# A two-mixture metaformer on eight cores: a bank per token tile for the transposed input of each mixture, its rounding shared by two engines, and VectorE's first weight pieces one slot earlier

## The edit

The two transposes at the head of a mixture go to different banks (tile 0 to `bank`, tile 1 to `other`), and each signals for itself. ScalarE rounds tile 0 to `xh`, VectorE rounds tile 1; VectorE then makes `xl` in two instructions of 128 columns. TensorE waits for both parts. VectorE's `wl` pieces 0, 1 and 2 move from the slots behind `kvf`, behind `vbd` and behind `gate_parts` to the slots behind `smp`, behind `kvf` and behind `vbd`.

```diff
-LO_PIECES = dict(samples=0, kv=1, sim=1, norm1=1, resid=2)
+LO_PIECES = dict(samples=1, kv=1, sim=1, norm1=0, resid=2)
...
                 bank, other = ((pA, pB), (pB, pA))[n]
-                turned(bank, 2 * n + 1).then_inc(xT_mm, 1)
+                for t in range(TT):
+                    pe.wait_ge((xn0_done, xn1_done)[t], 2 * n + 2)
+                    transpose((bank, other)[t][:, 0:P], xn[:, t], ident).then_inc(xT_mm, 1)
                 keep_clock(KEEP["input"])
...
-                pe.wait_ge(x_hi, n + 1)
+                pe.wait_ge(x0_hi, n + 1)
+                pe.wait_ge(x1_hi, n + 1)
                 hidden(0)
...
-                act.wait_ge(xT_mm, n + 1)
-                fn(xh[:], bank[:, 0:PIX], ACT.Copy).then_inc(x_hi, 1)
+                act.wait_ge(xT_mm, TT * n + 1)
+                fn(tile(xh, 0), bank[:, 0:P], ACT.Copy).then_inc(x0_hi, 1)
...
-                dve.wait_ge(x_hi, n + 1)
-                tt(xl[:], bank[:, 0:PIX], xh[:].bitcast(F32), ALU.subtract).then_inc(x_lo, 1)
+                dve.wait_ge(xT_mm, TT * n + 2)
+                nc.vector.tensor_copy(tile(xh, 1), other[:, 0:P]).then_inc(x1_hi, 1)
+                dve.wait_ge(x0_hi, n + 1)
+                tt(tile(xl, 0), bank[:, 0:P], tile(xh, 0).bitcast(F32), ALU.subtract)
+                dve.wait_ge(x1_hi, n + 1)
+                tt(tile(xl, 1), other[:, 0:P], tile(xh, 1).bitcast(F32), ALU.subtract).then_inc(x_lo, 1)
```

More of the change, by code:

```diff
@@ L250, in metaformer @@
         tok_mm = (x1t_mm, x2t_mm, x3t_mm)
-        xT_mm, x_hi, x_lo, resid_done = sem("xT_mm"), sem("x_hi"), sem("x_lo"), sem("resid_done")
+        xT_mm, x0_hi, x1_hi, x_lo, resid_done = sem("xT_mm"), sem("x0_hi"), sem("x1_hi"), sem("x_lo"), sem("resid_done")
         gate_mm, shift_done, ex_done, down_done, comb_done = (sem("gate_mm"), sem("shift_done"), sem("ex_done"),
```

## What the kernel has to compute

```python
x = x + conv0(_ln_c(x))                 # deformable attention over 256 pixels, 128 channels
t = _to_tokens(x)                       # 256 tokens x 128
t = t + _L0_ffn_ref(_ln_t(t), ...)      # mixture 0: 8 experts, 128 -> 512 -> 128, top 2 of 8
x = _from_tokens(t, x)
x = x + _L1_conv_ref(_ln_c(x), ...)     # channel attention from max and mean
t = _to_tokens(x)
t = t + _L1_ffn_ref(_ln_t(t), ...)      # mixture 1, the same shape

def _L0_ffn_ref(x, gate_w, w1, b1, w2, b2):
    topk_vals, topk_idx = jax.lax.top_k(x @ gate_w.T, 2)
    comb = zeros.at[rows, topk_idx].add(softmax(topk_vals))
    for e in range(8):
        h = jax.nn.gelu(x @ w1[e].T + b1[e], approximate=False)
        out = out + comb[:, e:e + 1] * (h @ w2[e].T + b2[e])
```

## Baseline

| what | value |
|---|---|
| time, median of 3 (lowest to highest) | 85.75 us (85.75 to 85.81) |
| the profiled execution: its own time, its span | 85.67 us, 83.9 us |
| spans of the cores, granted clock | 83.4 to 83.9 us, 0.996 to 1.0 |
| busy: PE, DVE, ACT, POOL | 76.5, 60.8, 59.8, 52.9 us |
| first matmul of mixture 0 and of mixture 1 (L486) | at 20.72 and 56.17 us |
| last matmul of mixture 1 ends, next DVE instruction (L948) starts | 80.56, 80.58 us |
| `smp` (L800, DVE) starts and ends; `msk` (L804, DVE) starts | 10.24, 10.67; 11.53 us |
| ScalarE's pair of `wh` pieces 0 and 1 (L600) starts, lasts | 10.29, 1.14 us |

### Its profile

The page is one execution under the profiler, slowest core; times in us unless marked ns, Lnnn a source line. Parts: engine busy times, 40 slices in busy tenths (PEclk is TensorE's granted clock), DMA queues, the critical chain, the costliest instruction groups (busy, mean ns, idle before and its releaser), DMA issues.

```text
span 83.9 us, 1678 instructions; the slowest of 8 cores (83.4 to 83.9 us)
## 1 busy us (share of the span) xinstructions
PE 76.5 (91%) x541; PEld 63.4 (76%) x541; DVE 60.8 (72%) x177; ACT 59.8 (71%) x140; POOL 52.9 (63%) x61
## 2 busy tenths in 40 slices
PE   5997988899999999999999987989999999999940
PEld 2355457254999999999998744639999999999930
DVE  1244658877996846669998767547898995999980
ACT  4243998596999999999999035536969987696700
POOL 1030020579949899999967098892049999996300
PEclk9999999999999999999999999999999999999999
DMA  1479999999999999999999972610000382000001
GB/s 20 117 164 300 322 238 334 268 336 252 334 309 299 295 303 332 324 328 340 346 309 311 299 274 98 213 45 0 0 0 8 86 198 99 0 0 0 0 0 63
DMA packets 4920, 15.86 MB, mean 189 GB/s; under 512 B 552, under 2 KB 1200, under 8 KB 4912
## 3 DMA queue, kind: packets, MB, share of 16 engines
q1 hardware_dynamic: 3040, 9.58, 37.9%
q0 software_dynamic: 1584, 5.77, 23.2%
q10 hardware_dynamic: 288, 0.41, 2.1%
HBM read 15.62 MB, written 0.14 MB: 188 GB/s over the span
## 4 chain that ended last, share of the span: by engine, by line
PE 38%; POOL 24%; issue 18%; DVE 12%; DMA 3%; ACT 1%; POOLq 0%; DVEq 0%; ACTq 0%
POOL wl L997 13%; POOL wh L1002 6%; PE pY L516 5%; PE pY L512 5%; PE pY L513 4%; PE pH L453 4%; PE pH L455 4%; PE pH L454 4%; POOL rstd L1007 3%; DMA xt_in<-in_xt 3%; PE pH L342 2%; POOL acc L1022 2%; DVE bns L745 1%; PE pA L368 1%; PE pY L358 1%
## 5 line engine op out<-in xcount | busy, mean ns | idle before, releaser
L997 POOL TENSOR_TENSOR wl<-raw,wh 128x512 fp32r<-128x512 f32 x27 | 34.1, 1283 | 7.1 <-DVE comb L922 4.8
L676 ACT ACTIVATE pH<-pH,par 128x256 f32<-128x256 f32 x60 | 24.1, 452 | 3.4 <-PE pH L455 2.2
L934 DVE TENSOR_TENSOR hl<-pH,hh 128x512 fp32r<-128x512 f32 x30 | 20.4, 688 | 4.9 <-ACT hh L685 4.4
L512 PE MATMUL pY<-hh,wh 128*128 128x256 f32 x64 | 18.3, 286 | 0.0
L516 PE MATMUL pY<-hl,wh 128*128 128x256 f32 x64 | 18.2, 285 | 0.0
L513 PE MATMUL pY<-hh,wl 128*128 128x256 f32 x64 | 17.9, 280 | 0.0
L342 PE MATMUL pH<-idle 128*128 128x512 bf16 x57 | 16.5, 421 | 0.9 <-DVE idle L977 0.9
L453 PE MATMUL pH<-xh,wh 128*128 128x256 f32 x56 | 15.9, 284 | 0.0
L455 PE MATMUL pH<-xl,wh 128*128 128x256 f32 x56 | 15.8, 282 | 0.0
L454 PE MATMUL pH<-xh,wl 128*128 128x256 f32 x56 | 15.8, 282 | 0.0
L685 ACT ACTIVATE hh<-pH 128x512 fp32r<-128x512 f32 x19 | 11.4, 600 | 1.6
(11 more groups left out here) (225 smaller groups left out, 112.2 us busy)
## 6 DMA issues: line engine op xcount, KB each, us to landing
raw<-in_weights SPq DMA_DIRECT2D x16, 512.0 KB, 9.4
wh<-in_weights POOLq DMA_DIRECT2D x11, 512.0 KB, 15.3
cb<-comb_rows SPq DMA_DIRECT2D x2, 384.0 KB, 5.5
par<-in_params ACTq DMA_DIRECT2D x1, 249.5 KB, 5.7
par<-in_params ACTq DMA_DIRECT2D x1, 152.0 KB, 3.0
xt_in<-in_xt SPq DMA_DIRECT2D x1, 128.0 KB, 2.8
x_c<-in_x SPq DMA_DIRECT2D x1, 128.0 KB, 5.6
out<-x_moe SPq DMA_DIRECT2D x1, 128.0 KB, 1.9
```

Of the source, the lines that this page charges most:

```text
L512: mm(y, hi, ring(hh, K)[:, part], start=j == 0, stop=False)
L676: last = fn(one, one, ACT.Gelu, bias=col(f"b1_{n}")[:, t:t + 1])
L934: tt(ring(hl, K), unit, ring(hh, K).bitcast(F32), ALU.subtract).then_inc(lo_done, 1)
L997: tt(w_rows(wl, i), raw_rows(i), w_rows(wh, i).bitcast(F32), ALU.subtract).then_inc(w_lo["pool"], 1)
```

## Expected

The prediction took TensorE's nearly gapless matmuls to bound each mixture, so an earlier first matmul ends it earlier; 0.10 and 0.10 us off and 0.09 on gave a 0.11 us gain, 85.64 us, range 85.38 to 85.88.

## Measured

Change in run time: +0.41%.

| | before | after |
|---|---|---|
| time, median of 12 runs (lowest to highest) | 85.65 us (85.34 to 85.94) | 86.00 us (85.66 to 87.74) |
| ratio after / before, 95% interval | | 1.0041 (1.0024 to 1.0057) |
| the profiled execution: its own time, its span | 85.67 us, 83.9 us | 85.99 us, 84.2 us |
| spans of the cores | 83.4 to 83.9 us | 83.3 to 84.2 us |
| busy: PE, DVE, ACT, POOL | 76.5, 60.8, 59.8, 52.9 us | 75.9, 62.1, 59.6, 52.9 us |

The kernel became slower by 0.41%, some 0.35 us; the forecast was 0.11 us faster.

The account below looks back on a forecast made before the run.

Parts of the forecast that it names:

- the new slot behind `smp` costs nothing: Attention: `wh` comes at about 10.9 and the 0.6 us are over when `msk` is released at 11.53; no cost.
- `wl` begin some 0.6 us behind the start of ScalarE's pair of `wh`: Slot behind `vbd`: ScalarE starts the pair at 12.85, so the first `wh` is there at about 13.47.
- The 0.09 us for the slot behind `vbd`: Attention: `wh` of piece 2 at about 13.47, VectorE started the slot at 13.40, `mx` follows at once; 0.09 us later.
- The heads, forecast at 0.10 us each: Heads of mixtures 0 and 1: ScalarE's 0.39 us rounding is split with VectorE, first matmul 0.10 us earlier in each.
- VectorE would not be later: Head of mixture 0: three short VectorE instructions end by about 21.0 (before 21.12), so gate and first `hl` aren't later.
- The opposite side that the prediction named: Mixture 0: VectorE's three instructions don't overlap, first `hl` 0.1 us later; with attention's 0.09, 85.85 us; slower by over 0.2%: 0.15.

## Looking back

### Why the prediction was wrong

The forecast was 85.64 us against a kernel before of 85.75; measured side by side they were 86.00 and 85.65 us, a ratio of 1.0041 (1.0024 to 1.0057).

**The main cause: the early slots put VectorE's `wl` pieces, and with them the landing of raw weight loads, on the attention's chain** (`smp`, `msk`, `kvf`, `kbd`, `mx`, each waiting for the one before). With the slots alone changed the kernel took 1.0063 (1.0042 to 1.0084) of the kernel before; with the heads alone changed, 1.0001 (0.9988 to 1.0013). The cost has three parts. A slot is a place in VectorE's program where it makes a piece of `wl`, the low part of the weights, from the raw piece and ScalarE's rounded `wh`. Distances are from the start of `smp`, and a quiet core is one in which ScalarE waited for no load at its first two pairs of `wh`.

- *In every core but where `xb` came late, a meeting of two engines.* The prediction said that the new slot behind `smp` costs nothing, because its `wh` comes at about 10.9 us and 0.6 us of work are over when `msk` is released at 11.53. That step failed. In the quiet cores the piece took 0.99 us and not 0.68, and `msk` came 0.38 us late. GpSimd's `xb` (an addition whose result goes into the residual) runs there, and `wl` ended 0.55 us behind `xb`'s end. With `xb` made by ScalarE the piece took 0.69 us, and the first matmul of mixture 0 came at 10.60 us in the place of 10.81, with 10.48 before. So 0.21 us was the meeting. The prediction took the duration of a `wl` piece from a slot with no GpSimd instruction beside it. "SBUF — State Buffer" of the Trainium skill, section "SBUF: two separate sides", says that a VectorE instruction with two SBUF inputs and a GpSimd instruction that reads SBUF exclude each other, that the first to start keeps the port pair for its whole instruction, and that the other fully blocks. The traces agree on which one gives way: where `wl` began 0.13 us ahead of `xb`, `wl` took its 0.69 us and `xb` 1.04 in the place of 0.61. They differ on how long: the engine that gives way ended some 0.13 us sooner than if it had done nothing before the other's end (`wl` 0.55 us behind it, with a length of 0.68 alone; `xb` 0.48, with 0.61 alone).
- *In every core, a `wl` that begins later than was reckoned.* For both slots the prediction let `wl` begin some 0.6 us behind the start of ScalarE's pair of `wh`. In the traces the waiting `wl` began 0.72 to 0.74 us behind it. So without any meeting, with `xb` made by ScalarE, `msk` was still 0.08 us late and `mx` 0.16.
- *In some cores, a wait for a load.* The time is that of the slowest core, and the prediction read when `wh` is ready from one core whose loads had come early enough. In core 0 of the kernel before ScalarE waited 0.42 us for the first load, and `msk` wasn't late at all, since VectorE needed the piece only behind `kvf`; with the slots of before and the new heads, a wait of 0.29 us for the second load left `mx` at its 3.76. After the change the slowest core waited 0.18 and 0.41 us at two pairs of pieces, and its first matmul of mixture 0 came at 11.42 us, 0.94 later than before and 0.61 later than in the quiet cores. With the first raw load issued behind the load of `x_c`, the cores that waited 0.20, 0.70 and 2.21 us had their `msk` at 1.69, 2.19 and 3.70 us, with 1.67 elsewhere.

In the profiled execution the wait is the largest part in the slowest core, 0.61 us where the others together are 0.33. How much of the metric's 0.35 us it makes over many executions isn't shown. Taking away the meeting alone didn't make the kernel faster: with ScalarE's `xb` the ratio was 1.0068 (1.0051 to 1.0084), of which 0.24 us lay in mixture 0 and came with that edit. Over the runs that the ratios count and whose cores are on record, the slowest core's span was above 83.9 us in 8 of 9 after the change, 4 of 4 with the slots alone, 4 of 4 with ScalarE's `xb`, 6 of 10 with `xb` released later, 3 of 5 with one filler matmul fewer and 1 of 2 with the first load later; it was so in none of 10 with the heads alone and in none of 34 of the kernel before. That follows the slots, but it doesn't part the waits from what every core loses: with the slots alone a core that waited for no load reached 84.0 us. Nor are the cores of the 12 runs of the kernel before beside the changed one on record; their times reach 85.94 us.

**The 0.09 us for the slot behind `vbd`** was the whole loss that the prediction counted in the attention. It reckoned `wh` of piece 2 at 13.47 with VectorE ready at 13.40. By the 0.72 us above `wl` can begin only some 0.1 us later than that, and measured without the meeting `mx` was 0.16 us late, so the term was too small. In the quiet cores of the changed kernel it didn't show by itself, since the first slot had already made `msk` and `mx` late by 0.37 to 0.38. In the slowest core `mx` was 0.98 us late.

**The heads, forecast at 0.10 us each**, won about that or more, but by another way, so the size was in part luck. The first matmul came only 0.04 us sooner behind `xn`: VectorE's 0.29 us did replace ScalarE's 0.39, but the matmul began 0.10 us behind the end of VectorE's instruction, and 0.04 behind the end of ScalarE's before. One filler matmul fewer didn't move it. Mixture 0 from its first matmul on was 0.12 us shorter, and the stretch behind it 0.04; from mixture 1's first matmul to the output's store it was 0.07 by the means. The prediction had said only that VectorE would not be later. That VectorE reached the gate and the first `hl` sooner agrees with the traces (the second `hl` began 4.40 us behind the first matmul before, 4.28 after), but no run isolated it.

**The opposite side that the prediction named**, VectorE's three short instructions one after the other, did not happen: they started at 21.11, 21.32 and 21.52 us, 0.2 us apart as forecast. The kernel became slower on a path for which the prediction had no term.

**The sum**, for a quiet core: 0.33 us lost up to the first matmul of mixture 0 (0.21 by the meeting and 0.16 by the later beginning of `wl`, less the first head's 0.04); 0.12 and 0.04 won behind it; and 0.07 in mixture 1, by the means over the cores. That leaves 0.10 us on. Over all counted runs the median core's span was on average 83.58 us after and 83.41 in 20 runs of the kernel before, taken on another occasion; the slowest core's was 84.18 and 83.69. So the slowest core lost more than the median one, as waits in some cores would make it.

### What to carry to other kernels

A slot that "has room" between two instructions of a critical chain needs three checks: what the piece waits for in the core with the latest load and not in the core of the page, what runs on GpSimd beside it, and whether the chain can do without it at its worst. When one core's trace shows no wait, look at all cores for the same line: here one core of eight showed a 0.42 us wait for the load before the change, hidden by slack that the change then removed. And a change in two parts is to be priced part by part, since the heads alone, with the third piece still in their way, already broke even.

### What the runs showed of the hardware

- A VectorE subtraction of two SBUF tiles (128x512) that meets a GpSimd addition of SBUF data and begins second ends 0.55 us behind the other's end: it took 0.99 to 1.03 us where the overlap was longest, 0.81 and 0.93 where it was shorter, 0.68 to 0.69 alone. Where it began first it took 0.69, and the addition 0.97 and 1.04 in the place of 0.61. The `hl` subtractions of the mixtures, with one operand in PSUM, took 0.69 us beside GpSimd's `wl`.
- TensorE began 0.10 us behind the end of VectorE's rounding, where it waited for two engines in turn, and 0.04 us behind the end of ScalarE's at the same place, where it waited for one. Behind VectorE's `attT`, for which it waited alone, it was 0.06 us (core 7 after: 17.94 and 0.29 long, matmul at 18.29). So the 0.10 is not a property of VectorE's results in general.
- The landing of the first 512 KB weight load varied between cores, though its place in the queue is the same in all of them: with a 128 KB load ahead of it, five cores of eight still waited for nothing, and one waited 2.21 us. In that one TensorE's granted clock fell to 0.50 behind 2 us with 0.12 us of matmuls.
- With `xb` added to ScalarE's program in the attention, a pause of ScalarE appeared far behind it: 0.40 us idle between two of its own instructions in mixture 0, in all eight cores, where the changed kernel has 0.09 us. The reason is not shown.
